# Targets' features gathered in given order ahead of the sorted stage, and dense chunks redistributed

## What was changed

- The gathers of x for the targets leave the groups. They run in the edges' given order, while the sort runs, in 14 pieces through a ring of 9 buffers; each piece is completed by ScalarE with features, weight and target, and stored. A row of edge_rows now holds x of the target too (98 instead of 34 elements), so that a tile of stage A needs two gathers instead of three. ScalarE copies the edge part out of the gathered rows (`edge`, `dst_at`).
- 24 of the 98 dense chunks (EARLY) run alone between the sort and stage A; their z alternates between two banks of PSUM. The other 74 are spread over the groups as 2, 1, 2, 1, and so on (STEPS); the loop over stage A goes by 4 groups.
- The zeroing of the sums is issued between the stores of the rows. Sums are scattered three groups back, as before.

```diff
+    CHUNKS = -(-N // CH)
...
+    STEPS = ((0, 1), (2,), (3, 4), (5,))
+    EARLY = CHUNKS - (GROUPS // 4 * 6 + sum(len(STEPS[r]) for r in range(GROUPS % 4)))
+    ROW0 = N - (CHUNKS - EARLY) * CH
+    assert 5 < EARLY and ROW0 <= EARLY * CH
...
+    ROW = META + F
+    PIECE, RING = 14, 9
+    assert T % PIECE == 0
+    ROUNDS = T // PIECE
...
-    meta = nc.dram_tensor("edge_rows", [T * P, META], F32, kind="Internal").ap()
+    meta = nc.dram_tensor("edge_rows", [T * P, ROW], F32, kind="Internal").ap()
...
-        edge = sb("edge", [P, T, META])
+        edge = sb("edge", [P, T, EF + 1])
+        dst_at = sb("dst_at", [P, T], I32)
...
+        def z_done_before(k, c):
+
+            d = chunk_no(k, c, 0)
+            return d - 1 if isinstance(d, int) and d < EARLY else d
+
+        def early_steps():
+            return [(0, s - EARLY) for s in range(EARLY)]
+
+        def piece(n):
+            return slice(n * PIECE, (n + 1) * PIECE)
...
+            def store_rows(n):
+                k = n % RING
+                sp.wait_ge(row_set, n + 1)
+                sp.wait_ge(piece_x[k], 16 * PIECE * (n // RING + 1))
+                sp.dma_start(meta.rearrange("(p t) w -> p t w", t=T)[:, piece(n), :], row_ring[k])\
+                  .then_inc(piece_out[k], 16)
+
+            def load(k, c):
+                d = chunk_no(k, c, 0)
+                if alive(d):
+                    wait(sp, xd_t, d)
+                    sp.dma_start(xd[:, :], chunk(x, chunk_row(d))).then_inc(xd_in, 16)
+
+
+            for n in range(ROUNDS - EARLY // 3):
+                store_rows(n)
+                zero_sums(-(-GROUPS // (ROUNDS - EARLY // 3)))
+            for n, (k, c) in enumerate(early_steps()):
+                load(k, c)
+                if n % 3 == 2:
+                    store_rows(ROUNDS - EARLY // 3 + n // 3)
...
-            over_groups(sp, GROUPS, body_a)
+            over_groups(sp, GROUPS, body_a, step=4)
...
+
+            pool.wait_ge(dst_in, 48)
+            for n in range(ROUNDS):
+                k = n % RING
+                wait(pool, piece_out[k], 16 * (n // RING))
+                for j in range(PIECE):
+                    gather(row_ring[k][:, j, META:ROW], x, dst_i[:, n * PIECE + j:n * PIECE + j + 1], piece_x[k])
 
             pool.wait_ge(at_set, 1)
-            pool.wait_ge(meta_out, 16)
-            edges(0)
-            edges(1)
             for i in range(GROUPS + 3):
                 q = i % 2
                 if i < GROUPS:
-                    wait(pool, a_edge[q], (i // 2 + 1) * (16 * G))
                     wait(pool, a_xt_ps, i - 1)
+                    wait(pool, a_edge, i - 1)
                     for j, t in enumerate(tiles(i)):
-                        gather(xg[q][:, j, F:2 * F], x, src_at[:, t:t + 1], a_xg[q])
-                        gather(xg[q][:, j, 0:F], x, dst_at(t), a_xg[q])
-                if i + 2 < GROUPS:
-                    edges(i + 2)
+                        gather(xg[q][:, j, ROW:ROW + F], x, src_at[:, t:t + 1], a_xg[q])
+                    if i == 0:
+                        for k in range(RING):
+                            pool.wait_ge(piece_out[k], 16 * len(range(k, ROUNDS, RING)))
+                    for j, t in enumerate(tiles(i)):
+                        gather(xg[q][:, j, 0:ROW], meta, edge_at[:, t:t + 1], a_xg[q])
...
+            pool.wait_ge(a_edge, GROUPS)
...
-                        gather(xg[q][:, j, 0:F], sums, dst_at(t), b_pg[q])
+                        gather(xg[q][:, j, 0:F], sums, dst_at[:, t:t + 1], b_pg[q])
...
+            pe.wait_ge(weights_set, 2)
+            for k, c in early_steps():
+                dense_t(k, c)
+                dense_in(k, c)
+                dense_z(k, c)
+                dense_h(k, c)
+                dense_o(k, c)
...
+                steps = STEPS[r]
...
-                        last_mm = tr(p_t[:, j * P:(j + 1) * P], xg[q][:, j, :], ident[:, :])
+                        last_mm = tr(p_t[:, j * P:(j + 1) * P], xg[q][:, j, META:META + 2 * F], ident[:, :])
...
+            def edge_part(n):
+
+                k = n % RING
+                wait(act, piece_out[k], 16 * (n // RING))
+                nc.scalar.copy(row_ring[k][:, :, 0:EF], ef_st.rearrange("p (t f) -> p t f", f=EF)[:, piece(n), :])
+                nc.scalar.copy(row_ring[k][:, :, EF], base[:, piece(n)])
+                nc.scalar.copy(row_ring[k][:, :, EF + 1].bitcast(I32), dst_i[:, piece(n)]).then_inc(row_set, 1)
+
+            for n in range(RING):
+                edge_part(n)
...
+            for k, c in early_steps():
+                dense_x1t(k, c)
+                dense_sqv(k, c)
+                dense_sq(k, c)
+                dense_xt(k, c)
+                dense_silu(k, c)
+                store(k, c)
...
+                    wait(act, a_xg[q], (h + 1) * (32 * G))
+                    nc.scalar.copy(edge[:, grp(i), :], xg[q][:, :, 0:EF + 1])
+                    nc.scalar.copy(dst_at[:, grp(i)], xg[q][:, :, EF + 1].bitcast(I32)).then_inc(a_edge, 1)
...
+
+            dve.wait_ge(exps, 2)
+            ch.step(STT(tmp_b, ew2, 0.0, tmp_a, ALU.max, ALU.add))
+            ch.mark(TT(base, tmp_b, ew, ALU.mult))
+            ch.step(TT(dst_f, src_f, dst_f, ALU.not_equal))
+            TT(base, base, dst_f, ALU.mult).then_inc(base_set, 1)
...
+            for k, c in early_steps():
+                if alive(chunk_no(k, c, 2)) or alive(chunk_no(k, c, 5)):
+                    begin_roots(k, c)
+                    for n in range(ROOT_STEPS):
+                        rsqrt_step(ch, n, NE + 2 * R)
+                        if n == 0:
+                            dense_v(k, c)
+                        if n == 6:
+                            dense_var1(k, c)
+                        if n == 8:
+                            dense_var2(k, c)
+                    ch.need(ch.root)
+                else:
+                    dense_var1(k, c)
+                    dense_var2(k, c)
+                dense_x1(k, c)
+                dense_out(k, c)
...
+                two = len(steps) > 1
+                roots = two and (alive(chunk_no(k, steps[-1], 2)) or alive(chunk_no(k, steps[-1], 5)))
                 if roots:
-                    begin_roots(i, 1)
```

More of the change, by code:

```diff
@@ L50, in over_groups @@
     for i in range(lag):
-        body(i, i % step, i // 2)
+        body(i, i % step, i // 2, i // step)
     n = chain.n if chain else 0
@@ L56, in over_groups @@
         for r in range(lag, lag + step):
-            body(k * step + r, r % step, k * (step // 2) + r // 2)
+            body(k * step + r, r % step, k * (step // 2) + r // 2, k + r // step)
     if chain:
@@ L169, in gnn @@
         AT = 9 * 2 * F
-        edge_st = y_flat[:, AT:AT + T * META].rearrange("p (t w) -> p t w", w=META)
-        AT += T * META
+        row_ring = [y_flat[:, AT + PIECE * ROW * k:AT + PIECE * ROW * (k + 1)].rearrange("p (t w) -> p t w", w=ROW)
+                    for k in range(RING)]
+        AT += RING * PIECE * ROW
         ef_st = y_flat[:, AT:AT + T * EF]
@@ L185, in gnn @@
         assert AT <= T * 2 * F
-        xg = [sb(f"xg{q}", [P, G, 2 * F]) for q in range(2)]
+        xg = [sb(f"xg{q}", [P, G, ROW + F]) for q in range(2)]
         xt = [sb(f"xt{q}", [P, G * P]) for q in range(2)]
@@ L330, in _ @@
             sp.wait_ge(pads_set, 1)
-            for a, t in ((dst, dst_i[:, :]), (edge_w, ew), (edge_w2, ew2)):
+            load_edges(sp, dst_i, dst, dst_in)
+            for a, t in ((edge_w, ew), (edge_w2, ew2)):
                 load_edges(sp, t, a, edges_in)
@@ L357, in _, with body_a @@
             sp.wait_ge(zero_set, 3)
[L358 to L367, removed]
+            def store_rows(n):
[5 more added lines that the diff above has]
+            def load(k, c):
+                d = chunk_no(k, c, 0)
+                if alive(d):
[8 more added lines that the diff above has]
+                    store_rows(ROUNDS - EARLY // 3 + n // 3)
+            def body_a(i, r, h, k):
+                q = r % 2
+                steps = STEPS[r]
+                load(k, steps[0])
                 if live(i - 3):
@@ L371, in body_a, with body_b @@
                                  sm[1 - q][:, :, :]).then_inc(a_lin[1 - q], 16)
-                load(1)
-            def body_b(i, r, h):
+                if len(steps) > 1:
+                    load(k, steps[1])
+            def body_b(i, r, h, k):
                 q = r % 2
@@ L505, in dense_in, with dense_z, dense_t @@
                     wait(pe, xdt_set, d)
-                    for k in range(4):
-                        last_mm = tr(p_d[:, k * P:(k + 1) * P], xd[:, k * P:(k + 1) * P], ident[:, :])
+                    for j in range(4):
+                        last_mm = tr(p_d[:, j * P:(j + 1) * P], xd[:, j * P:(j + 1) * P], ident[:, :])
                     last_mm.then_inc(xd_t, 1)
-            def dense_z(i, half):
-                d = chunk_no(i, half, 1)
+            def dense_z(k, c):
+                d = chunk_no(k, c, 1)
```

(154 more changed lines are left out.)

112 lines of the change are left out of this document (50 added, 62 removed).

## The computation

```python
Wh = h @ W + b                                    # layer 0
sim = dot(Wh[row], Wh[col]) / max(|Wh[row]| * |Wh[col]|, EPS)
base = adj_v * softplus(deg_coeff[0] * deg_v + deg_coeff[1]) * (row != col)
prop_pos = segment_sum((base * relu(sim))[:, None] * Wh[col], row)
prop_neg = segment_sum((base * -relu(-sim))[:, None] * Wh[col], row)
x = layernorm(x + scale * (c[0] * prop_pos + c[1] * prop_neg + c[2] * Wh))
m_ij = silu(silu(concat(x[row], x[col], edge_feat) @ We1.T + be1) @ We2.T + be2)   # layer 1
agg = segment_sum(m_ij, row)
x = layernorm(x + silu(concat(x, agg) @ Wn1.T + bn1) @ Wn2.T + bn2)
```

## The kernel as it stood

| | before |
|---|---|
| median of 3 runs | 1740.99 us (1734.85 to 1743.59) |
| profiled execution: its own time / its span | 1739.24 / 1737.5 us |
| busy, share of the span | TensorE 69%, VectorE 69%, ScalarE 39%, GpSimd 67% |
| 400 to 800 us: busy TensorE / VectorE / ScalarE / GpSimd | 311.93 / 283.60 / 173.74 / 304.77 us |
| 400 to 800 us: granted TensorE clock, share of full speed | 0.84 |
| chain of waits, share of the span | PE 42%, DVE 24%, issue 22%, ACT 6%, POOL 2%, DMA 1% |
| VectorE, one dense operation of 128x512 (400 to 1000 us) | x1d 692, vd 692, od 681, var1 686, var2 678 ns |
| VectorE, reduction of sq to n2, 128x512 | 682 ns |
| DMA, mean over the span | 76 GB/s |

### One profiled run, no edit

The page is one execution under the profiler, slowest core; times in us unless marked ns, Lnnn a source line. Parts: engine busy times, 40 slices in busy tenths (PEclk is TensorE's granted clock), DMA queues, the critical chain, the costliest instruction groups (busy, mean ns, idle before and its releaser), DMA issues.

```text
span 1737.5 us, 34773 instructions
## 1 busy us (share of the span) xinstructions
PE 1203.6 (69%) x6462; PEld 933.5 (54%) x6462; DVE 1190.3 (69%) x4072; ACT 678.4 (39%) x1337; POOL 1169.6 (67%) x1190
## 2 busy tenths in 40 slices
PE   0105777777777777777777777746777777777773
PEld 0004666666666666666666666634454454455442
DVE  7773677777777677777776777766666667766663
ACT  2002444444444444444444444424444444444441
POOL 1037677777777777777777777335777777777764
PEclk9998888888888888888888888866888788878886
DMA  9922223323333233233332332221111111111110
GB/s 252 421 103 47 75 78 84 83 77 77 83 80 82 77 83 83 77 77 82 80 83 77 82 84 77 63 70 30 36 35 32 35 35 38 35 33 34 33 26 13
DMA packets 128422, 132.82 MB, mean 76 GB/s; under 512 B 77188, under 2 KB 83025, under 8 KB 128118
## 3 DMA queue, kind: packets, MB, share of 16 engines
q1 hardware_dynamic: 76112, 68.14, 13.6%
q0 software_dynamic: 37632, 34.88, 9.6%
q10 hardware_dynamic: 14630, 29.31, 4.6%
HBM read 58.69 MB, written 74.06 MB: 76 GB/s over the span
## 4 chain that ended last, share of the span: by engine, by line
PE 42%; DVE 24%; issue 22%; ACT 6%; DVEq 3%; POOL 2%; DMA 1%; ACTq 0%; SPq 0%; POOLq 0%
PE p_e L498 7%; PE p_o L498 5%; PE p_z L649 4%; DVE y_all L875 3%; DVE rw L1035 3%; DVE rw L1037 3%; PE p_o L643 3%; PE p_t L532 3%; DVE ry L1039 3%; PE p_w L565 3%; PE p_z L498 2%; PE p_t L547 2%; PE p_s L569 2%; PE p_e L491 2%; PE p_x L524 2%
## 5 line engine op out<-in xcount | busy, mean ns | idle before, releaser
L411 POOL DMA_INDIRECT edge<-edge_rows,edge_at x196 | 186.5, 951 | 165.6 <-DVE src_at L943 106.2
L419 POOL DMA_INDIRECT out_dram<-sm,out_at x196 | 208.7, 1065 | 96.1 <-issue 61.2
L415 POOL DMA_INDIRECT prop_sums<-sm,sum_at x196 | 191.9, 979 | 107.9 <-issue 57.9
L411 POOL DMA_INDIRECT xg<-prop_sums,edge x196 | 190.4, 971 | 69.2 <-issue 55.1
L411 POOL DMA_INDIRECT xg<-in_x_dram,edge x196 | 195.4, 997 | 59.7 <-issue 59.7
L411 POOL DMA_INDIRECT xg<-in_x_dram,src_at x196 | 190.5, 972 | 59.7 <-issue 59.7
L491 PE MATMUL p_e<-rows,ones_b 65*128 65x512 bf16 x98 | 47.0, 479 | 159.6 <-DVE x1d L1051 159.6
L699 ACT ACTIVATE sqd<-p_e 128x512 f32<-128x512 f32 x98 | 58.5, 597 | 250.1 <-PE p_e L498 250.1
L498 PEld LDWEIGHTS p_o<-n_w,hd 128*128 128x128 f32 x784 | 146.4, 261 | 9.7
L532 PE MATMUL p_t<-x1t,wt 128*128 128x512 f32 x196 | 107.4, 630 | 58.0 <-ACT x1t L706 58.0
L498 PEld LDWEIGHTS p_e<-z_w,xdt 128*128 128x128 f32 x784 | 143.8, 258 | 6.3
(11 more groups left out here) (237 smaller groups left out, 3152.8 us busy)
## 6 DMA issues: line engine op xcount, KB each, us to landing
prop_sums<-y_all SPq DMA_DIRECT2D x49, 512.0 KB, 13.7
xd<-in_x_dram SPq DMA_DIRECT2D x98, 256.0 KB
out_dram<-od ACTq DMA_DIRECT2D x98, 256.0 KB
prop_sorted<-sm SPq DMA_DIRECT2D x49, 128.0 KB
edge_rows<-y_all ACTq DMA_DIRECT2D x1, 3332.0 KB, 13.7
xd<-prop_sorted SPq DMA_DIRECT2D x25, 128.0 KB
edge<-edge_rows,edge_at POOLq DMA_INDIRECT x196
xg<-in_x_dram,src_at POOLq DMA_INDIRECT x196
```

The lines of the kernel that those rows point to most:

```text
L411: nc.gpsimd.indirect_dma_start(to, None, table, bass.IndirectOffsetOnAxis(ap=index, axis=0))\
L415: nc.gpsimd.indirect_dma_start(table, bass.IndirectOffsetOnAxis(ap=index, axis=0), of, None)\
L419: nc.gpsimd.indirect_dma_start(table, bass.IndirectOffsetOnAxis(ap=index, axis=0), of, None, bounds_check=N - 1, oob_is_err=False).then_in ...
```

## Forecast, written ahead of the run

Two coinciding limits, GpSimd's DMA issue and the TensorE-ScalarE-VectorE chain, were both to shrink: 198 us saved over 49 groups against 171 us for 24 chunks run alone, net -27 us. With doubt about early steps: 1716 us, 8 in 10 between 1662 and 1768.

## Timing with the edit

The edit cost 5.8% of the run time.

The changed kernel takes 1840.93 us (median of 4 runs, 1838.69 to 1842.37) against 1741.24 us before: 1.0578 times as long, 95% interval 1.0547 to 1.0608. Its profiled execution has a span of 1838.0 us. The ratios here go by fast runs: of the six runs with sums scattered four groups back, 1780.45 us, 1.7% above their fastest, stands in the median and the range but not in the ratio. The page of the changed kernel: the span, busy time by engine, and three groups of its costliest instructions (busy, mean ns of one | idle time before them and what ended it).

What follows compares the result with a forecast made beforehand.

Steps and rivals of the forecast that it cites:

- GpSimd as the limit before: Sorted stage after the sort: GpSimd issues 16 indirect DMAs per group without a gap, 1.277 us each, 20.4 us per group.
- The chain of waits through TensorE, ScalarE and VectorE as a second limit: Sorted stage: these waits, none for a DMA, also take 20.45 us per group, so both limits must shrink.
- Twelve DMAs per group: Sorted stage: with the 196 target gathers gone, GpSimd has 12 DMAs or 15.3 us left per group.
- the 20.85 of the forecast: Sorted stage, two-chunk group: the chain's 20.45 us plus an estimated 0.4 us for new ScalarE copies.
- A pair of groups at 32.5 us: Sorted stage: two chains of 20.45 us, less 8.8 for one chunk, plus 0.8 for copies; 16.4 us per group taken.
- The two copies new on ScalarE: Sorted stage, ahead of x1t: two ScalarE copies per group add an estimated 0.4 us.
- The price of the 24 chunks in front: Before the groups: 24 chunks alone at 6.8 us, 163 us, plus some 8 us for the last rows; 171 us together.
- The rest unchanged: The second stage, from 1180 us on, was claimed to stay as it was.
- The prediction's case for the other side: Sorted stage: one-chunk groups stay at 14.5 us, 17.5 on average, saving 145 against 171: 1767 us; slower given 0.23.

## Afterwards

### Why the prediction was wrong

The prediction was 1716 us (1662 to 1768), faster. It was measured at 1840.93 us. The main cause is one wait in GpSimd's queue, which the prediction put at nothing. GpSimd issues in program order: gathers for group i, scatter of the sums of group i-3, gathers for group i+1. The scatter waits for `sm`, the sums that VectorE writes at the end of a group, and the ready gathers behind it wait too; it takes 17.6 us from that `sm` to the group that the gathers feed. Putting the scatter one group further back, and nothing else, brought the changed kernel from 1840.93 to 1766.32 us; TensorE's wait for gathered rows fell from 148.5 to 0.6 us. Two back instead of three gave 2588.2 us.

Step by step:

- GpSimd as the limit before, 20.4 us per group of back-to-back DMAs: it fits all runs. Moving the scatter four back in the kernel before changed nothing (ratio 0.9998), as a queue without gaps can't be shortened by its order.
- The chain of waits through TensorE, ScalarE and VectorE as a second limit of the same length, 20.45 us: not shown to be a limit of its own. A loop of four groups put 30.4 us of idle time on VectorE in the kernel before, and it took 1741.89 us, as long as without, while TensorE's granted clock over the groups went from 0.84 to 0.88. TensorE there waited for gathered rows 20 times (34.0 us) instead of once (5.5 us), so the chain ran with time to spare at GpSimd's pace; whether it had room before, or gained it by the clock alone, these runs don't tell apart.
- Twelve DMAs per group, 15.3 us, as all that GpSimd asks: this is the step that failed. The count and price were right (24 take 30 us per pair), but GpSimd was taken as an amount of work and not as a queue with a wait in it. The order was harmless while GpSimd had 16 DMAs per group; with 12 it waited 8 us per pair, and a pair took 38.2 us instead of 32.5. The excess lies in the short groups: in one pair of the changed kernel the two-chunk group took 20.7 us (821.34 to 842.01), near the 20.85 of the forecast, and the one-chunk group before it 18.0 us (803.36 to 821.34) instead of 12.
- A pair of groups at 32.5 us by the engines' own chain, 16.4 us per group with a margin: mis-sized. The sum itself, 2 x 20.45 - 8.8 + 0.8, is 32.9 and not 32.5, a slip that the margin covers. The two copies new on ScalarE, for which it put 0.4 us without a source, took 0.31 and 0.20 us. With the sums scattered four groups back a group took 17.51 us, a pair 35.0. The one-chunk group was well read: TensorE's opening transposes stand at 804.99, 816.86 and 840.09 us there, so 11.9 us for one chunk against 12. The two-chunk group took 23.2 us, not 20.85: its transposes of the dense chunk (tile `p_x`) now wait 2.3 us until VectorE's scan has read the messages of the short group before it from the same tile, work that the second chunk had covered.
- More time at half clock behind such waits was left out too. With VectorE's loop written out as well, the same work of a two-chunk group took 21.67 us at a granted clock of 0.89 and 26.35 us at 0.70. The Trainium skill, TensorE: Matmul & The Clock Gate, section "HAM oscillation — how this bites in real kernels", describes a kernel whose waits return TensorE to the half clock again and again; this trace agrees in part (eight matmuls of p_w behind a wait took 1.92 us in the slow group), as its waits are for VectorE and not for a DMA, and as behind a wait of the same length they took 1.06 us in the fast group.
- The price of the 24 chunks in front, 171 us: somewhat too high. The groups began at 283.8 us and not near 304, and before at 138.2 us and not near 133 (the first two were 15 us apart, not 20.4), so 145.6 us later. Most chunks went at 6.2 us each (transposes at 159.75, 165.96 and 172.17 us), 6.5 us on average over the 19 from 153.09 to 276.59 us, not at 6.8; and for the last rows TensorE waited 1.74 us ahead of the first group, not 8.
- The rest unchanged: right, 625.4 and 626.5 us from the last group to the end.

The sum was to be +171 - 198 = -27 us. It was +145.6 - 46.2 + 1.1 = +100.5 us. Of the 152 us that the groups fell short, 87 went with the scatter put one group back; the other 65 are the pair that was sized too short. Even with sums four back the change didn't pay: 17.51 us per group gives back 133.4 us (973.9 - 840.5), less than its late start costs (290.3 - 138.2 = 152.1 us), and the kernel took 1766.32 us. The prediction's case for the other side, 17.5 us per group and 1767 us, meets that kernel's numbers by luck and not this one's: it put the time into a one-chunk group of 14.5 us, and there that group took 11.9 us and the two-chunk group was the longer one.

The 50.9 us of the new wait for the scan were read from a trace, and no run took that wait away; what the groups would take without it is open. Leaving the scatters out altogether gave 1790.7 us in its one run and not the 1766.32 us of four back; 18.9 of the 24 us between them are longer matmuls at a granted clock of 0.84 instead of 0.86, and why the clock was lower is open too.

### What to carry to other kernels

Before taking DMAs out of an engine's queue, go through what is left in program order: a wait that never held up a full queue can become a loop over the whole stage once the queue has slack, and everything behind it waits too. Work that is taken out of one group can uncover what it had covered in the next, so that a pair costs more than the sum of its parts. And a chain of waits without a gap doesn't prove a limit, nor is its length fixed where TensorE's clock moves with the waits: add idle time to it and see whether the end moves.

### What the runs showed of the hardware

- An indirect DMA kept GpSimd about as long for each of three row sizes: 944 ns median for edge rows of 136 bytes in the kernel before, 944 ns for those of 392 bytes and 958 ns for rows of x of 256 bytes in the changed kernel, each with 0.30 us ahead of it where they stand back to back.
- VectorE stood 2.7 to 3.2 us idle at the start of a pass, ten times over the stage, where its loop body held four groups, in both kernels, and not where it held two or the loop was written out. With four, the instruction queue moved 102 packets instead of 37 in the kernel before.
- VectorE's gaps and TensorE's clock went together, twice: without them the granted clock of the stage was 0.82 instead of 0.86 (changed kernel with its sums scattered four groups back, 1784.11 instead of 1766.32 us), and with them 0.88 instead of 0.84 (kernel before, same time). Over all runs of these kernels the clock of the whole execution was 0.824 to 0.839 instead of 0.840 to 0.860, and 0.840 to 0.855 instead of 0.827 to 0.852. Why, these runs don't show.
